# A six-block transformer kernel: the layer stage with the scores placed directly behind the weighted values of another tile, and new orders of four engines

## What was changed

Only the tables of orders and their sort keys change; each phase does what it did. In PE's order `1s6` now stands directly behind `1y8`, where five to seven phases (q, k, x, v, tr) stood between them. The scores keep their lag of 6 and the weighted values theirs of 8. The other phases of PE, and those of ScalarE, VectorE and GpSimd, get other places and partly other lags: the feed-forward's second matmul `2o` and the scores on VectorE come at other places, the norm phases `d1` to `d4` move by one slot, the input transpose `x` goes from lag 3 to 2, and GpSimd's `n0` and `p0` change lags.

```diff
 C_ORDER = {
-    "pe": "1b06 1a06 2g26 2a26 1v06 1b16 2a18 2g16 1a16 1y8 1q14 1k04 1x3 1v15 2tr5 1s6 1p07 2g07 1k14 1o8 1p17 "
-          "2o8 2a07 1q03",
-    "act": "2sh5 1f07 1q05 1b07 1a07 1s18 1v07 1a17 1b17 1f17 2g27 1q15 2g17 1o09 1o19 1x4 1k05 2tr6 1v16 1p08 2g08 "
-           "1k15 1s07 1p18",
-    "dve": "1q04 1n05 1d10 1n15 1d20 1n25 1n35 1d30 1n45 1i07 1n55 1d41 2a18 2tr5 1u17 2a26 1n65 1n75 1i17 1n85 1r04 "
-           "1q14 1r14 1s06 1s16 2sh4 1k04 2ag4 2ep4 1k14 1o8 2o8 1l14 2a07 1l04 1u06",
-    "pool": "1q16 1n17 2sh6 1q06 1k06 1k16 1p08 1d1 1p18 1n06",
+    "pe": "1o9 1p08 2g26 1b16 2g16 1q14 1a16 2g06 1v05 1k04 2tr5 2a18 2a28 1y8 1s6 1x2 1k14 1v15 2a07 1p17 1q03 "
+          "1a05 2o8 1b05",
+    "act": "1b06 1p08 1f16 2g26 1q14 1b16 2g16 1a16 1f06 2g06 2sh4 1k04 1v05 2tr5 1o08 1o18 1x2 1k14 1s16 1q03 "
+           "1v15 1p17 1s06 1a05",
+    "dve": "1l05 1k15 2a08 1l15 1d32 2ag5 2o9 1u17 2ep5 1q04 1n05 1o9 1i17 1n15 1r04 1u07 1n25 1n35 1d21 2tr5 "
+           "1n45 1d10 1n55 1n65 1n75 1i07 1n85 1d42 1q14 1r14 1k04 1s16 2a18 2sh4 2a28 1s06",
+    "pool": "1k15 1d2 2sh5 1p17 1n05 1n15 1p07 1q14 1q04 1k04",
 }
@@
-SLOT = {"ab": 14.8, "c": 11.6, "de": 25.4}
+SLOT = {"ab": 14.8, "c": 11.316, "de": 25.4}
 BEGIN = {
     "ab": {"pe": -0.7, "act": -3.5, "dve": -10.8, "pool": -18.7},
-    "c": {"pe": 469.1, "act": 460.6, "dve": 471.2, "pool": 459.6},
-    "de": {"pe": 3302.5, "act": 3287.2, "dve": 3283.2, "pool": 3316.1},
+    "c": {"pe": 477.55, "act": 478.88, "dve": 475.61, "pool": 478.43},
+    "de": {"pe": 3266.79, "act": 3245.41, "dve": 3247.24, "pool": 3260.95},
 }
```

## What the kernel has to compute

```python
def attn_layer(x, Wqkv, qs, ksc, Wo):
    q, k, v = split(x @ Wqkv, 3)                    # 16 heads of 64
    q = l2norm(q) * qs; k = l2norm(k) * ksc
    q = q * cos * scale + rotate_half(q) * sin * scale
    k = k * cos / scale + rotate_half(k) * sin / scale
    out = softmax(mask(q @ k.T * 8)) @ v            # window of 32
    return out @ Wo

def ffn_layer(x, g, bln, W1, b1, W2, b2):
    xn = layernorm(x) * g + bln
    a, gate = split(xn @ W1 + b1, 2)
    return a * gelu(gate) @ W2 + b2

for i in range(6):
    x = attn_layer(shift_tokens(x), ...) + x
    x = ffn_layer(shift_tokens(x), ...) + x
```

## The kernel as it stood

| | before |
|---|---|
| time, median of 3 (us) | 4329.48 (4317.6 to 4334.51) |
| the profiled execution: time, span (us) | 4337.59, 4335.7 |
| busy share of the span | PE 95%, VectorE 84%, ScalarE 78%, GpSimd 61% |
| chain that ended last, by engine | PE 74%, VectorE 14%, ScalarE 8% |

### One profiled run, no edit

How to read it: one execution, slowest core, us unless ns; L and a number is a source line. 1 busy time by engine, 2 the same in 40 slices (tenths; PEclk the granted TensorE clock), 3 DMA queues, 4 the chain that set the end, 5 groups by cost and what they waited for, 6 DMA issues and landing times.

```text
span 4335.7 us, 150399 instructions
## 1 busy us (share of the span) xinstructions
PE 4129.3 (95%) x61520; PEld 3085.9 (71%) x61520; DVE 3657.2 (84%) x11101; ACT 3374.8 (78%) x9585; POOL 2644.3 (61%) x2210
## 2 busy tenths in 40 slices
PE   7999989999999999999999999999999789999999
PEld 5777756666666666666666666666666578888888
DVE  4665699999999999999999999999999567766766
ACT  3455478989999899989999899989999556566665
POOL 3444477777777777767777777777777333333331
PEclk9888899999999999999999999999999889999999
DMA  3000000000000000000000000000000100000000
GB/s 103 4 4 4 5 2 4 4 4 4 29 5 3 4 29 4 4 4 3 29 5 4 4 29 4 4 4 9 26 9 9 29 2 4 4 4 4 4 4 7
DMA packets 65257, 46.42 MB, mean 11 GB/s; under 512 B 29220, under 2 KB 63032, under 8 KB 63800
## 3 DMA queue, kind: packets, MB, share of 16 engines
q1 hardware_dynamic: 64568, 36.78, 3.0%
HBM read 28.48 MB, written 2.10 MB: 7 GB/s over the span
## 4 chain that ended last, share of the span: by engine, by line
PE 74%; DVE 14%; ACT 8%; issue 2%; POOL 1%; SPq 0%; DMA 0%; DVEq 0%; POOLq 0%; ACTq 0%
PE ps L570 61%; PE ps L574 14%; DVE BIG L1133 5%; ACT BIG L922 4%; ACT BIG L914 4%; DVE sm L1144 3%; DVE BIG L1141 1%; POOL BIG L1594 1%; DVE BIG L1138 1%; DVE sm L1141 1%; ACT ps L914 1%; DVE BIG L1137 1%; DVE BIG L1211 0%; DVE sm L1133 0%; DVE x_sb L1133 0%
## 5 line engine op out<-in xcount | busy, mean ns | idle before, releaser
L570 PE MATMUL ps<-WB,BIG 128*128 128x128 f32 (+2 forms) x8576 | 1959.9, 365 | 64.6 <-DVE BIG L1141 46.1
L914 ACT ACTIVATE BIG<-ps 128x512 f32<-128x512 f32 (+5 forms) x3168 | 1440.8, 513 | 517.5 <-PE ps L574 337.9
L1594 POOL TENSOR_TENSOR BIG<-BIG,sm 128x512 f32<-128x512 f32 (+1 forms) x864 | 1223.1, 1425 | 700.3 <-DVE sm L1345 517.5
L570 PEld LDWEIGHTS ps<-WB,BIG 128*128 128x128 f32 (+1 forms) x8576 | 1142.3, 192 | 349.2 <-issue 178.0
L1594 POOL TENSOR_TENSOR BIG<-BIG 128x512 f32<-128x512 f32 x768 | 966.3, 1279 | 92.4 <-DVE BIG L1133 92.3
L574 PEld LDWEIGHTS ps<-t_ident,BIG 128*128 128x128 f32 x6016 | 725.8, 146 | 355.9 <-issue 232.6
L574 PE MATMUL ps<-t_ident,BIG 128*128 128x128 f32 x6016 | 915.9, 283 | 53.6 <-DVE BIG L1133 24.1
L1144 DVE TENSOR_REDUCE sm<-BIG 128x8 f32<-128x512 f32 (+3 forms) x1472 | 880.8, 615 | 36.1 <-ACT BIG L922 33.4
L570 PEld LDWEIGHTS ps<-BIG 64*64 64x64 f32 (+2 forms) x37888 | 629.7, 131 | 347.4 <-issue 159.7
L570 PE MATMUL ps<-BIG 64*64 64x64 f32 (+4 forms) x37888 | 767.0, 226 | 70.4 <-ACT ps L914 20.3
L1597 POOL TENSOR_TENSOR sm<-sm,halfn 128x1 f32<-128x1 f32 (+2 forms) x336 | 290.5, 871 | 750.2 <-DVE sm L1137 418.2
(11 more groups left out here) (121 smaller groups left out, 3037.6 us busy)
## 6 DMA issues: line engine op xcount, KB each, us to landing
WB<-in_Wqkv SPq DMA_DIRECT2D x6, 1536.0 KB, 7.1
XS<-y_sb SPq DMA_DIRECT2D x96, 63.0 KB
y_sb<-in_ctx SPq DMA_DIRECT2D x16, 256.0 KB, 3.3
WB<-in_Wo SPq DMA_DIRECT2D x6, 512.0 KB, 8.6
x_sb<-in_x SPq DMA_DIRECT2D x8, 256.0 KB, 5.0
WB<-in_F_W SPq DMA_DIRECT2D x1, 2048.0 KB, 8.9
WB<-in_F_W SPq DMA_DIRECT2D x8, 256.0 KB, 4.9
out<-x_sb SPq DMA_DIRECT2D x8, 256.0 KB, 2.3
```

Source lines behind the costliest of these rows:

```text
L570: return te.matmul(o, l, r, start=start, stop=stop, skip_group_check=not check)
L914: return se.activation(o, i, ACT.Copy)
L1594: return pe_.tensor_tensor(o, a, b, op)
```

## Expected

PE's own order was taken to bound the layer stage; joins saving 0.7 to 1.0 us a group gave 35 to 49 us over 48 groups, with little idle gain counted: about -45 us, to 4284 us, range 4245 to 4324.

## On the chip

About level: a run takes 0.29% less time than it did.

| | before | after |
|---|---|---|
| time, median (us) | 4327.33 (4317.6 to 4334.51, 8 runs) | 4313.06 (4308.4 to 4323.69, 8 runs) |
| ratio to before | | 0.9971 (95% interval 0.9957 to 0.9984) |
| the profiled execution: span (us) | 4335.7 | 4311.2 |

The kernel became 0.29% faster, some 13 us (7 to 19 by the interval), inside the band of 0.5% and not the 45 us of the forecast. The two profiled executions lie 24.5 us apart; the one of before was 10 us above the median of its kernel.

The account below looks back on a forecast made before the run.

Parts of the forecast that it names:

- The saving of each joined run: Layer stage, PE: three of eight small runs per group lose entry and exit, 0.7 to 1.0 us a group, 35 to 49 us.
- The 2.9 us: Layer stage: a group's 58.7 us less 55.8 us of PE's plain work; 1.0 idle, 1.9 at changes between 64x64 and 128-row work.
- the exit by four transposes: Layer stage, PE: the four transposes behind a small run took 0.59 us instead of 0.44.
- the entry by one run: Layer stage, PE: a small run behind four wide instructions cost 1.28 us instead of 1.09.
- The idle time of PE: Layer stage: 1.0 us a group; an order hiding a third of all idle time would give some 15 us more, little counted.
- VectorE as the cap on a faster group: Layer stage: VectorE's 55.7 us of work would be 97% of a 57.6 us group, limiting gain from less PE idle time.
- The way to the other side: Layer stage: VectorE and PE wait for each other, 2 us lost a group against 0.9 saved, about 4380 us; slower 0.12.

## Looking back

### Why the prediction was wrong

The forecast was -45 us (4284 us, range 4245 to 4324). The median came out at 4313 us, inside the range, but the change is -13 us by the ratio 0.9971 (0.9957 to 0.9984), a quarter to a third of what was forecast.

The change put two runs of 64 small (64x64) matmul instructions of PE, weighted values and scores, back to back, three times in each group of four attention tiles and one feed-forward unit; "joined run" means such a pair. A group is measured from one of ScalarE's copies into the shift buffer to the next, and a quiet group is one without long waits, behind the first five and away from a change of layer.

**The main cause: the joined run outran its instruction fetch.** The step that failed is the one that let a joined run last the sum of its parts without an entry and an exit. 23 times PE stood still for 0.3 to 2.4 us within a joined run of 128 small matmul instructions or directly behind it, 30.5 us in all; the layer stage of the kernel before has no such gap. PE's program comes in packets of 16 KB, 256 instructions. Each of these gaps begins at an instruction whose number is 192 or 193 modulo 256, and each ends 1.2 to 1.5 us after a packet has landed. A joined run is itself 256 instructions in 2.1 us, so it always holds a block's beginning; at 23 of these the next block was not yet there. The groups with the long gaps (over 1 us) took 58.6 to 61.5 us instead of 57.03, and beyond the first five groups and outside the changes of layer they cost 29 us together. Moving the block beginnings by 21 repeated small matmuls in three of 192 tiles, with nothing else changed, cut the gaps from 30.5 to 12.3 us and the 47 groups by 15.3 us, and gave a ratio of 0.9940 (0.9921 to 0.9960) in place of 0.9971. Moving them by 38 and 30 instructions with added waits made other groups break, at the same numbers. Setting the scores two phases apart again left 4.7 us of gaps. The prediction had no term for this.

**The saving of each joined run, 0.24 to 0.34 us from its entry and exit: right in kind, too small.** A quiet group fell from 58.33 to 57.03 us, by 1.30 where 0.7 to 1.0 was forecast. With the join alone undone under the new orders a quiet group took 58.75 us, so each of the three joins is worth 0.57 us there, and the new orders without them are 0.42 us a group slower than the old ones. The 2.9 us that I had set out to explain, in a mean group of 58.7 us, were 2.5 us in a quiet one; the mean also holds the slower groups at the start and at the changes of layer. I had priced the exit by four transposes (0.15 us) and the entry by one run (0.19 us), and did not see what else a second run puts between wide work: its own wait for a weight or a mask (one such wait, of 0.26 us, stood ahead of the first run where the two were set apart). What makes up the rest was not separated. The Trainium skill, "TensorEngine Tiling (Array Packing)", section "Key Properties", says that a change of tiling mode drains TensorE; that joined runs are cheaper than single ones agrees with it.

Part of the near miss is luck. Had the gaps cost nothing, the change would have been worth about 14 + 29 = 43 us by the medians (an estimate from the figures above), close to the forecast of 45, but only because joins worth more than forecast stood against a loss at the start of the stage that was not in the sum.

**The idle time of PE, of which I counted little as gain: it grew.** In 500 us of the stage it went from 8.7 to 11.4 us instead of shrinking; 3.7 us of the 11.4 are three of the gaps above, so the other idle time shrank by 0.9 us.

**VectorE as the cap on a faster group: did not happen.** In four quiet groups of 228 us PE was busy for 225.9 us and VectorE for 216.0 (95%): the cap was PE's own order.

**The ends of the stage, which were left out of the sum.** The first shift copy of the stage came 15.3 us later than before, and from the last one to the end of the kernel it took 7.1 us less; together 8 us lost of the 32.7 that the 47 groups gained. Two more kernels with the same program up to this copy put it 3.0 and 4.2 us later still, so the 15.3 is good to a few us only. With the layer stage alone in the kernel the start came 5.0 us later and the end took 1.4 us more (one run each), so some 10 us of the start would arise in the overlap with the stage before. In that overlap VectorE's first normalised tile of the layer stage is written at 549.6 us instead of 523.5. Its norm phases, which only the first layer has, moved unevenly: `d1` kept its lag, `d2` and `d4` stand one slot later and `d3` two. Whether this delay is the cause was not tried. The way out of the stage also ran at a lower mean clock; what that cost was not measured. In the two profiles, before and then after, over 120 us from the end of the stage (busy us of PE, PEld, DVE, ACT, POOL; clock, DMA, GB/s):

```profile
3400.00:3520.00 120.00, 90.34 (x814) 67.66 (x812) 66.12 (x262) 47.37 (x132) 35.16 (x45) 0.72 0.10 26
```

```profile
3380.00:3500.00 120.00, 86.38 (x717) 63.44 (x717) 58.89 (x228) 36.58 (x99) 29.92 (x38) 0.66 0.10 26
```

**The way to the other side** (orders tied so closely that the engines wait for each other) was real but not met by this change: putting the scores behind the weighted values under the old orders, five phases earlier on PE and nothing else moved, made the kernel 8.3% slower, with most groups at 65 to 67.5 us. The change carried the orders that feed it.

### What to carry to other kernels

A saving found on the path of one engine is only kept if that engine also gets its instructions: where very many short instructions stand in one piece, look in PE's timeline for a gap "issue" in the midst of a run, and count the instructions up to it. If all gaps share one number modulo 256, as the 23 did here, the block beginning is the suspect; here its place was moved with a few cheap instructions, and the gaps moved or went. Price a steady loop by a mark that comes once in each turn and look at every turn, not at the mean: here quiet turns were 1.3 us better and turns with a long gap 0.3 to 3 us worse, and the mean alone would have told that the change was worth half of what it was.

### What the runs showed of the hardware

- A run of 128 pairs of 64x64 weight loads and matmuls takes 2.1 us, 8 ns an instruction. A block of instructions that landed at 1669.56 us was used from 1670.86 on. What makes its packet start late is open: in five groups in a row with such a gap (14 to 18) it started 11.2 to 11.4 us behind the shift copy, that is about 1 us into the joined run, while PE had passed the beginning of the block before that 1.9 to 5.6 us earlier. Nor is it told why the two other joined runs of the group, with block beginnings at the same places, seldom broke, and why groups 20 and 38 stayed whole.
- Right at or behind the three longest of these gaps (2.2 to 2.4 us) the granted clock fell to the lower of its two levels (1.2 GHz for 2.4); behind the others, of 2.0 us and less, it did not. For the gap of 2.43 us in group 24 these are the windows around it (PE idle 2.6 of the first 4 us, then a mean clock of 0.66):

```profile
2070.00:2074.00 4.00, 1.43 (x64) 1.29 (x64) 0.45 (x4) 1.88 (x5) 3.44 (x2) 0.91 0.92 372
2074.00:2078.00 4.00, 4.00 (x17) 2.22 (x14) 3.11 (x12) 2.37 (x11) 1.48 (x3) 0.66 0.53 153
```

  The two wide matmuls behind it took 1.92 us instead of 1.02, and the group 61.5 us instead of 57.0, 2 us more than the gap explains. Other DMA traffic was heavy in that window (372 GB/s); whether it lengthened this gap was not tested.
- A PE instruction that carries two satisfied waits took about 0.106 us, some thirteen times one of the small matmuls' instructions.
